# Attention with a feed-forward block: finished sums of two rounds turned together by products with a picking matrix

**Profiler page.** One profiled execution on the slowest core, in us unless ns is written; L12 is line 12 of the kernel. 1 busy time (PEld: TensorE's weight loads), 2 busy tenths in 40 slices (PEclk: granted clock), 3 DMA queues, 4 the chain that ended last, 5 costly groups with the idle time before them and its releaser, 6 DMA issues.

```text
span 866.5 us, 14132 instructions
## 1 busy us (share of the span) xinstructions
PE 795.6 (92%) x5068; PEld 248.9 (29%) x5068; DVE 761.0 (88%) x910; ACT 624.6 (72%) x1189; POOL 155.6 (18%) x231
## 2 busy tenths in 40 slices
PE   6548899999999999999999999999999999889886
PEld 3323422222222222222222222222222222235554
DVE  2557789999999999999999999999999997777777
ACT  3503468888888888888888888888888887754432
POOL 5311244430000000000000000000000340144443
PEclk9757769999999999999999999999999999999999
DMA  5423320111000000000000000000000000000001
GB/s 165 119 87 83 91 84 20 69 29 63 25 23 26 22 20 20 20 21 21 20 20 23 24 24 25 24 20 20 20 22 20 20 3 2 2 0 1 26 25 49
DMA packets 16877, 30.42 MB, mean 35 GB/s; under 512 B 4456, under 2 KB 12520, under 8 KB 16104
## 3 DMA queue, kind: packets, MB, share of 16 engines
q1 hardware_dynamic: 15688, 23.24, 8.2%
q10 hardware_dynamic: 1120, 6.29, 2.2%
HBM read 22.97 MB, written 5.77 MB: 33 GB/s over the span
## 4 chain that ended last, share of the span: by engine, by line
PE 75%; DVE 8%; ACT 6%; issue 5%; DMA 3%; SPq 1%; POOL 0%; ACTq 0%; POOLq 0%; DVEq 0%
PE ps L1047 29%; PE ps L1035 23%; PE ps L1001 10%; ACT prob L560 3%; PE ps L1149 3%; PE ps L1164 2%; PE ps L1068 2%; PE ps L974 2%; ACT acc_sb L549 2%; DVE mx L681 2%; DMA k_pieces<-pck 1%; DVE rest L805 1%; DVE rest L801 1%; DMA kop<-k_pieces 1%; DVE kop L761 1%
## 5 line engine op out<-in xcount | busy, mean ns | idle before, releaser
L681 DVE TENSOR_REDUCE mx<-ps 128x1 f32<-128x1024 f32 x512 | 603.7, 1220 | 33.4 <-PE ps L1001 27.2
L560 ACT ACTIVATE prob<-ps 128x512 f32<-128x512 f32 x1024 | 532.5, 605 | 107.7 <-PE ps L1035 107.5
L1035 PE MATMUL ps<-qop,kop 51*128 51x512 bf16 x1024 | 315.5, 386 | 8.8 <-ACT prob L560 5.2
L1047 PE MATMUL ps<-prob,vop 128*32 128x512 f32 x2048 | 273.4, 607 | 3.0
L1001 PE MATMUL ps<-kop,qop 48*128 48x512 f16 x1024 | 263.3, 393 | 13.5 <-DMA kop<-k_pieces 12.1
L1035 PEld LDWEIGHTS ps<-qop,kop 51*128 51x128 f16 x1024 | 77.9, 94 | 354.3 <-ACT prob L560 288.5
L398 POOL TENSOR_TENSOR mpc<-mx,zeros 128x16 bf16<-128x16 f32 x32 | 7.0, 220 | 535.0 <-DVE mx L681 535.0
L1001 PEld LDWEIGHTS ps<-kop,qop 48*128 48x128 bf16 x1024 | 51.6, 94 | 88.0 <-DVE mx L681 67.3
L1047 PEld LDWEIGHTS ps<-prob,vop 128*32 128x32 f32 x2048 | 40.7, 108 | 61.1 <-issue 42.8
L1149 PE MATMUL ps<-qop,upT 128*128 128x512 f16 x128 | 48.6, 379 | 9.4 <-DVE rest L801 9.3
L1149 PE MATMUL ps<-qop,upT_fine 128*128 128x512 f16 x128 | 48.5, 379 | 0.0
(11 more groups left out here) (107 smaller groups left out, 430.6 us busy)
## 6 DMA issues: line engine op xcount, KB each, us to landing
qop<-q_pieces SPq DMA_DIRECT2D x64, 192.0 KB
q_pieces<-pcs SPq DMA_DIRECT2D x16, 192.0 KB, 3.3
fraw<-in_L_ffn_W_up ACTq DMA_DIRECT2D x2, 1024.0 KB, 7.9
xr<-in_L_attn_x SPq DMA_DIRECT2D x4, 512.0 KB, 7.4
fraw<-in_L_ffn_W_gate ACTq DMA_DIRECT2D x2, 1024.0 KB, 5.0
fraw<-in_L_ffn_W_down ACTq DMA_DIRECT2D x2, 1024.0 KB, 7.5
kop<-k_pieces SPq DMA_DIRECT2D x8, 192.0 KB
out<-kop SPq DMA_DIRECT2D x3, 512.0 KB, 2.9
```

Of the source, the lines that this page charges most:

```text
L560: nc.scalar.activation(prob[:, t % PSLOTS, :], ps[:, 4 + slot_of(t) % 3, :], ACT.Exp, scale=SCALE).then_inc(prob_done, 1)
L681: v.tensor_reduce(mx[:, c % 2, p:p + 1], ps[:, 2 * (p % 2):2 * (p % 2) + 2, :], AX.XY, ALU.max, negate=True).then_inc(max_done, 1)
L1035: pe.matmul(ps[:, 4 + slot_of(t) % 3, :], kop[rows, b, HG * hg + j, key:key + P], qop[rows, c, j, :], start=True, stop=True).then_inc(scor ...
L1047: pe.matmul(ps[VW * j:VW * (j + 1), ACC, :], vop[:, b, key_tile(t), HG * hg + j, :], prob[:, t % PSLOTS, :], start=(group == 0), stop=(gro ...
```

**Timings so far.**

| what | value |
|---|---|
| time, median of 3 | 867.53 us |
| profiled execution: its own time / its span | 868.3 us / 866.5 us |
| busy in the span: TensorE, VectorE, ScalarE, GpSimd | 92%, 88%, 72%, 18% |
| busy from 300 to 600 us: TensorE, VectorE, ScalarE | 98.6%, 96.9%, 84.8% |
| granted TensorE clock from 200 to 700 us | 1.00 |
| one round, from one pause of VectorE to the next (442.07 to 462.12 us) | 20.05 us |
| maxima, L681: x512, mean of one | 603.7 us, 1220 ns |
| exponentials, L560: x1024, mean of one | 532.5 us, 605 ns |
| transposes of the sums, L1068: x128, busy in all | 19.2 us |
| chain that ended last: TensorE, VectorE, ScalarE | 75%, 8%, 6% |

**Task.**

```python
def _L0_attn_ref(x, Wq, Wk, Wv, memory, memory_norm, memory_weight):
    q = x @ Wq.T
    k = x @ Wk.T
    v = x @ Wv.T
    qh = q.reshape(b, s, N_QUERY, N_HEAD, D_HEAD)      # b 2, s 1024, N_QUERY 4, N_HEAD 8, D_HEAD 8
    kh = k.reshape(b, s, N_HEAD, D_HEAD)
    vh = v.reshape(b, s, N_HEAD, D_HEAD)
    scale = np.float32(1.0 / np.sqrt(np.float32(D_HEAD)))
    scores = jnp.einsum('bsqhd,bthd->bqhst', qh, kh) * scale
    probs = jax.nn.softmax(scores, axis=-1)
    a_dot = jnp.einsum('bqhst,bthd->bsqhd', probs, vh)
    a_dot = a_dot.reshape(b, s, N_QUERY * N_HEAD, D_HEAD)
    sigma_q = jax.nn.elu(q.reshape(b, s, N_QUERY, D_KV))
    a_mem = sigma_q @ memory / (sigma_q @ memory_norm)
    a_mem = a_mem.reshape(b, s, N_QUERY * N_HEAD, D_HEAD)
    w = jax.nn.sigmoid(memory_weight)
    out = a_dot * (1.0 - w) + a_mem * w
    return out.reshape(b, s, D_MODEL)
...
x = _layernorm(x + _L0_attn_ref(x, ...), axis=-1)
x = _layernorm(x + _L0_ffn_ref(x, ...), axis=-1)     # ternary weights, silu(up) * gate, down; 256 -> 1024 -> 256
```

**Modification.** Before, each round transposes its own saved sums: four transposes of 112 x 128, 112 columns each, of which every second 16 columns are read. After, `select` runs in every even round from the third on, for the two rounds before it, and once behind the rounds. It multiplies each 128 queries of each of the two saved sums with a 112 x 36 matrix of ones and zeros that picks the 9 useful rows of each head: eight fp32 products with 36 columns. `normalize` also runs every second round, on both rounds' sums at once: 32 reciprocals and 256 products a partition in place of 16 and 128. The waits are recounted, and GpSimd builds the matrix once at the start.

```diff
--- before.py
+++ after.py
@@ -55,10 +55,11 @@
 PAIRS = HG * TPC
 VW = 32
 SELW = (HG - 1) * VW + VW // 2
+SUMS = DH + 1
 PSLOTS = 16
 JOBS = (2, 0, 1)
 ER = DE // P
-CONSTS = 6
+CONSTS = 7
 ONE_PAIR = (1.0 + 0x003C00 / 2 ** 23) * 2.0 ** -7
 EXP_BITS = 0x7F800000
 K_TOP = 13
@@ -90,7 +91,8 @@
         mrest = sb("mrest", [P, PAIRS])
         mpc = sb("mpc", [P, 2, P], BF16)
         mrow = sb("mrow", [PIECES * PAIRS, 2, P], BF16)
-        rden = sb("rden", [P, TPC, HG])
+        rden = sb("rden", [P, TPC, 2 * HG])
+        pick = sb("pick", [P, HG * SUMS])
         w1 = sb("w1", [P, 4])
 
         wraw = sb("wraw", [P, 3, DM])
@@ -361,6 +363,8 @@
             pool.wait_ge(ident_ready, 2)
             pool.memset(memd[:, :], 0.0).then_inc(memd_zero, 1)
             pool.tensor_copy(identb[:, :], identf[:, :]).then_inc(const_ready, 1)
+            pool.tensor_copy(pick[:, :].rearrange("p (j k) -> p j k", j=HG),
+                             identf[:, :].rearrange("p (j w) -> p j w", w=VW)[:, :, 0:SUMS]).then_inc(const_ready, 1)
             pool.memset(ones[:, :], 1.0).then_inc(const_ready, 1)
             pool.memset(negexp[:, :], -0.5).then_inc(const_ready, 1)
             pool.memset(mpc[:, :, :], 0.0).then_inc(const_ready, 1)
@@ -544,8 +548,8 @@
 
                 q = 4 * i + c
                 act.wait_ge(pv_done, TILES * (q + 1))
-                if not (isinstance(i, int) and q < 2):
-                    act.wait_ge(sel_ready, q - 1)
+                if q >= 2:
+                    act.wait_ge(sel_ready, q // 2)
                 nc.scalar.activation(acc_sb[:, c % 2, :], ps[:, ACC, :], ACT.Copy).then_inc(acc_saved, 1)
 
             def quad(i, c):
@@ -698,15 +702,15 @@
                         dve.wait_ge(mrow_in[c + 2], 32 * i)
                 v.tensor_copy(mrow[:, c % 2, :], ps[0:PIECES * PAIRS, bank, 0:P // 2].bitcast(BF16)).then_inc(mt_copied, 1)
 
-            def normalize(i, c):
-
-                q = 4 * i + c
-                sel = ps[:, MISC, SEL0:SEL0 + TPC * SELW].rearrange("p (t h w) -> p t h w", t=TPC, w=VW // 2)[:, :, 0:2 * HG - 1:2, :]
-                dve.wait_ge(sel_ready, q + 1)
+            def normalize(m):
+
+                i, b = m // 2, m % 2
+                sel = ps[:, MISC, SEL0:SEL0 + TPC * 2 * HG * SUMS].rearrange("p (t h k) -> p t h k", t=TPC, k=SUMS)
+                dve.wait_ge(sel_ready, m + 1)
                 v.reciprocal(rden[:, :, :], sel[:, :, :, DH]).then_inc(rden_done, 1)
-                dve.wait_ge(rden_done, q + 1)
-                v.tensor_tensor(attn[:, i, c // 2, :, HG * DH * (c % 2):HG * DH * (c % 2 + 1)].rearrange("p t (h d) -> p t h d", h=HG),
-                                sel[:, :, :, 0:DH], rden[:, :, :].unsqueeze(3).broadcast_to([P, TPC, HG, DH]),
+                dve.wait_ge(rden_done, m + 1)
+                v.tensor_tensor(attn[:, i, b, :, :].rearrange("p t (h d) -> p t h d", d=DH),
+                                sel[:, :, :, 0:DH], rden[:, :, :].unsqueeze(3).broadcast_to([P, TPC, 2 * HG, DH]),
                                 ALU.mult).then_inc(sel_used, 1)
 
             def quad(i, c):
@@ -717,8 +721,8 @@
                     take_max(*at(i, c, 2), range(0, split))
                 if exists(i, c, 1):
                     copy_mt(*at(i, c, 1))
-                if not is_first(i, c):
-                    normalize(*at(i, c, -1))
+                if c % 2 == 0 and not is_first(i, c):
+                    normalize((4 * i + c) // 2 - 1)
                 if exists(i, c, 2):
                     take_max(*at(i, c, 2), range(split, PAIRS // 2))
 
@@ -765,7 +769,7 @@
 
                 b, hs, tiles = chunk(g)
                 y = xr[:, tiles, :]
-                dve.wait_ge(sel_used, (30, 30, 31, QUADS)[g])
+                dve.wait_ge(sel_used, (15, 15, 15, 16)[g])
                 for st in range(TPC):
                     yt = y[:, st, :].rearrange("p (n k) -> p n k", n=NQ)
                     v.scalar_tensor_tensor(out=yt, in0=attn[:, NQ * hs:NQ * (hs + 1), b, st, :], scalar=w1[:, 3:4], in1=yt,
@@ -893,7 +897,7 @@
                     rest_pieces(g + 1)
                 make_hidden(ER * g + 4)
                 if g == 0:
-                    normalize(ITERS - 1, 3)
+                    normalize(QUADS // 2 - 1)
                     add_attention(3)
                 make_hidden(ER * g + 5)
                 if g:
@@ -1016,8 +1020,8 @@
 
                 if exists(i, c, 1):
                     pe.wait_ge(mt_copied, 4 * i + c + 2)
-                if not is_first(i, c):
-                    pe.wait_ge(sel_used, 4 * i + c)
+                if c % 2 == 0 and not is_first(i, c):
+                    pe.wait_ge(sel_used, (4 * i + c) // 2)
 
             def scores(i, c, t):
 
@@ -1060,13 +1064,14 @@
                         if r == ER - 1 and st % 2:
                             last.then_inc(down_ready, 1)
 
-            def select(i, c):
-
-                q = 4 * i + c
-                pe.wait_ge(acc_saved, q + 1)
+            def select(m):
+
+                pe.wait_ge(acc_saved, 2 * m + 2)
                 for st in range(TPC):
-                    last = pe.transpose(ps[:, MISC, SEL0 + SELW * st:SEL0 + SELW * (st + 1)],
-                                        acc_sb[0:SELW, c % 2, P * st:P * (st + 1)], identf[0:SELW, 0:SELW])
+                    for k in range(2):
+                        at0 = SEL0 + HG * SUMS * (2 * st + k)
+                        last = pe.matmul(ps[:, MISC, at0:at0 + HG * SUMS], acc_sb[0:SELW, k, P * st:P * (st + 1)], pick[0:SELW, :],
+                                         start=True, stop=True)
                 last.then_inc(sel_ready, 1)
 
             def quad(i, c):
@@ -1089,8 +1094,8 @@
                         turn_rows(0)
                     if HG * (tb + 1) == MISC_SLOT:
                         pe.wait_ge(prob_done, TILES * (4 * i + c) + MISC_SLOT - 2)
-                        if not is_first(i, c):
-                            select(*at(i, c, -1))
+                        if c % 2 == 0 and not is_first(i, c):
+                            select((4 * i + c) // 2 - 1)
                         if exists(i, c, 1):
                             turn_max(*at(i, c, 1))
                     if tb > 1:
@@ -1156,7 +1161,7 @@
                 if g:
                     pe.wait_ge(y2_done, 2 * g)
                 else:
-                    pe.wait_ge(sel_used, QUADS)
+                    pe.wait_ge(sel_used, QUADS // 2)
                     pe.wait_ge(acc_saved, QUADS)
                 for st in range(TPC):
                     for r in range(ER):
@@ -1237,7 +1242,7 @@
                 if g:
                     down(g - 1)
                 else:
-                    select(ITERS - 1, 3)
+                    select(QUADS // 2 - 1)
                 if g + 1 < CHUNKS:
                     turn_rows(g + 1)
                 up_gate(g, range(4, ER))
```

**Effect.** Change in run time: +3.0%.

The changed kernel takes 894.41 us (median of 5, 892.94 to 894.67) against 867.64 us before (median of 5): 26.8 us more, ratio 1.0302, 95% interval 1.0287 to 1.0316. The profiled execution took 892.94 us with a span of 891.1 us, so it is one of the quicker ones; beside the span of before, 866.5 us, it has 24.6 us more to be found.

The account below looks back on a forecast made before the run. VectorE's maxima set the pace, but in the changed pause TensorE's queue limits; 17 us in the loop and about 1 us behind it gave 867.5 + 18 = 885.5 us, predicted as 885 us, 877 to 890 us in 8 of 10 cases.

Parts of the forecast that it names:

- The wait: In the pause before VectorE's next maxima: VectorE stands 0.18 us after its last normalising product, waiting for TensorE's scores.
- VectorE's saving is worth nothing: In the pause, normalising once in two rounds gains nothing: without it VectorE just waits longer for the same TensorE product.
- A round without transposes gains nothing for TensorE: There the turn of the maxima needs GpSimd's last split, ending at 445.68, and starts at 445.73 already: no gain.
- What TensorE loses can't be caught up: Everything behind the new products in the pause comes 1.1 us later, and VectorE's maxima cannot catch up.
- The size of the products' time: In TensorE's queue in the pause: 16 instructions at 0.092 us, 1.47 us, where four transposes start over about 0.36 us.
- The clock: TensorE's granted clock in the rounds: the prediction had no term for a fall of it.
- The larger normalising may add 0.1 us: In the pause, 32 reciprocals and 256 products end about when the scores come, and may add 0.1 us.
- The way to the other side: Small products overlap their loads, VectorE closes the pause, one of two normalisings (about 0.4 us) saved: 862 us; faster 0.05.
- 17 us were forecast for the rounds: In the loop, 15 rounds at 1.1 to 1.2 us more each make 17 us.
- 1 us forecast: Behind the rounds, the last selection in the feed-forward part adds about 1 us.

**Why the prediction was right in its direction and too low in its size.**

The forecast was 885 us, 877 to 890 us; the kernel took 894.41 us. The main cause of the slowdown is that the eight fp32 products of every second round hold TensorE's queue for 1.70 us where four transposes held it 0.36 us, ahead of the scores for which VectorE waits. Its pause grows from 0.79 to 2.16 us in 14 rounds, 19.2 of the 24.6 us that the traces differ by. Another 4.9 us are falls of TensorE's clock behind these products. With the same change in bf16, where the loads of the eight products take 0.27 us in all, the kernel took 867.18 us against 868.3 before. With the fp32 products put into every round, four at a time, and the old normalising it took 882.78 us, 0.48 us more in each of 29 rounds.

The wait was foreseen. Two terms of the sum failed: the clock, which stood in it at nothing, and the time of the products, which was too small. The clock was the larger: without its 4.9 us the median would be 889.5 us as an estimate, inside the range.

**VectorE's saving is worth nothing.** Right. The prediction read it from the 0.18 us that VectorE stood behind its last normalising product. In a round without normalising the pause is 0.80 us against 0.79 us, and VectorE idles 0.68 us in it. In bf16, where all else is as fast as before, the rounds took 596.13 us against 595.99: no gain from half as many normalisings.

**A round without transposes gains nothing for TensorE.** Right: the turn of the maxima waits for GpSimd's split then (its load starts 0.11 us behind it, and 0.05 us behind it before the change). So nothing was to be earned in one round for what was lost in the other. The same 128 products show what that costs: four in every round lengthen two rounds by 0.96 us, eight in every second round by 1.37 us.

**What TensorE loses can't be caught up.** Right: each 1.34 us more of products shows as 1.37 us more of pause, and all of it is in the end of the rounds, since VectorE's maxima have no other gap in a round than one of 0.20 us, which is there before and after.

**The size of the products' time.** This step failed: the prediction took their spacing to be a fixed part and a part by columns, from 64 columns at 0.115 us down to 0.092 us for 36, and so 1.47 us for 16 instructions. Measured, the spacing is 0.113 us (1.97 us less the last one's 0.28, over 15), and with 18 columns it is the same, so at 64 columns and below there is no part by columns. The row with 64 columns already stood at this spacing, and nothing should have been taken off it. What sets it in place of the columns is argued and not shown. The weight loads are the likely one: each instruction has its own, of 128 columns, and in the same kernel the loads of fp32 weights with 32 columns, for the products with the values, start 0.007 us apart (eight in 0.16 us, the last 0.11 us long). No run changed the number of weight columns of the picking products alone. The Trainium skill, TensorE: Matmul & The Clock Gate, section LDWEIGHTS (loading the stationary operand), puts a load at columns / 1.2 ns, whatever the contraction dimension: about 107 ns for the 128 columns here, as an estimate. The trace agrees with that in the spacing, 0.113 us, but not in the recorded time of a load, which is 192 ns. The step cost about 0.2 us in each of 14 pauses, 3 us; that the prediction counted 15 pauses made up for 1 us of it.

**The clock.** This step failed too: the sum had no term for it. TensorE's granted clock fell from 2.4 to 1.2 GHz behind 4 of the 14 sets of products and cost 4.9 us in the profiled execution. It never fell in the rounds with transposes, nor in 29 rounds with half as many fp32 products in a run, nor with the bf16 products; with fp32 products of 18 columns it fell 6 times. So it takes the long runs of fp32 products for the clock to fall in this kernel; why it falls behind one run and not the next isn't shown. In the changed kernel the falls lie 167 us apart, which is the length of eight rounds with their one fall, but in the kernel with 18 columns they don't keep such a distance. The falls are no whim of the one profiled execution: the mean granted clock is 0.951 in all five of the changed kernel, 0.956 to 0.957 in the ten with bf16 products, 0.958 to 0.959 in the four with four fp32 products a round, and 0.957 to 0.961 in thirteen of the kernel before. Nor are the 1.7 us by which the five differ likely to be one fall more or less, since that would move their mean by 0.002 (the windows of the fall at 332 us lack 1.7 us of full clock, in a span of 891).

**The larger normalising may add 0.1 us.** It adds nothing: it ends at 459.11 us, and the scores let the maxima start only at 459.72.

**The way to the other side.** The prediction's way to a faster kernel, 862 us, asked for small products that cost no more than eight transposes and a pause closed by VectorE. In bf16 the first holds, and the second nearly: the maxima follow the normalising without idle time, with a pause of 0.76 us. Even so the time stayed as it was.

In sum: 17 us were forecast for the rounds and 23.9 came, with 1 us forecast and 1.9 us measured behind them. The medians differ by 2.2 us more than the two profiled executions: that of the changed kernel was 1.5 us below its median, that of the kernel before 0.7 us above its own.

**What to carry to other kernels.**

When an engine's work is made rarer, look at what its pause was closed by: here VectorE's normalising was in the shadow of TensorE's queue, so halving it gave nothing, while the work added to that queue stood ahead of the product that everyone waited for. Work that is gathered into every second round also gives up what a round could hide: here the round without it was no shorter. Cost a short fp32 product by its instructions, each with its weight load, and not by its columns: here a product is two instructions with two loads, a transpose one with one. And a run of many short products among long ones can also cost what comes behind it, by the clock, as it did here; look at the granted clock in windows of a microsecond before believing a sum.

**What the runs showed of the hardware.**

- The two instructions of fp32 products with 128 columns of weights start 0.115, 0.113 and 0.113 us apart on average at 64, 36 and 18 streamed columns. (The last is 1.96 us less the last one's 0.26, over 15.) Behind the first of each set it is 0.111 to 0.112 us in all three. The fp32 transposes, with loads of 140 ns, started 0.096 us apart behind their first, so this isn't the spacing of every fp32 load of 128 columns.
- The same eight products in bf16 are eight instructions, with loads of 96 ns instead of 192, started 0.025 to 0.027 us apart: 0.37 us in all against 1.97. The Trainium skill, TensorE: Matmul & The Clock Gate, section Weight-path perf modes — Fast Weight Load (FWL) and DoubleRow, has a faster load for 128 columns of weights that are not fp32. By that rule the trace agrees: 96 ns against 192 at the same 112 x 128 weights. Whether it is this that shortens the load wasn't tested apart, since a bf16 product also has one load in place of two.
- TensorE counts as busy for the whole microsecond (1.00) from 331 to 334 us, where its clock falls to 0.50; the busy share doesn't warn of it.
- All four falls of the changed kernel were over within 4 us (332 to 336 us, for one). With 18 columns five of six were; the sixth lasted from 499 to 506 us.
